# Transformer block on eight cores: one output projection chunk multiplied without splitting, and every engine's queue reordered

### What is the reference?

```python
x = _layernorm(x + _L0_attn_ref(x, ...), axis=-1)
x = _layernorm(x + _L0_xattn_ref(x, ctx_2048, ...), axis=-1)
x = _layernorm(x + _L0_ffn_ref(x, ...), axis=-1)

# _L0_attn_ref
w = jnp.exp(k)
y = jax.nn.sigmoid(q) * (jnp.cumsum(w * v, axis=1) / (jnp.cumsum(w, axis=1) + 1e-06))
u, g = jnp.split(y @ w_swiglu.T, 2, axis=-1)
return x + u * jax.nn.silu(g) @ w_out.T

# _L0_xattn_ref: 16 query heads for self, 16 for cross, 8 key and value heads each
q = _ln(_fp8_linear_pertensor(ln_out, wq, ...)); k = _ln(...); v = ...
core, xout = _gqa(q, k, v), _gqa(qx, kx, vx)
catq = _div_clamp_fp8(jnp.concatenate([core, xout], axis=-1), proj_smooth)
return jnp.einsum('bsi,oi->bso', catq, wproj) * (proj_in_scale * proj_w_scale)

# _L0_ffn_ref: softmax router, the top two of eight experts, rank 16 changes to W1 and W2
a = gelu_new(base_h1[:, None, :] + l1)
out = (a * combine[:, :, None]).sum(axis=1) @ W2 + ... + l2
```

### Which lines change?

Output projection chunk 1 leaves `SPLIT` and its three pieces of splitting work leave the ScalarE, VectorE and GpSimd queues; its matmuls take the loaded fp32 weights. The loading order, the split of low parts between VectorE and GpSimd, the banks of the projections and the order of nearly all calls of every engine are laid anew. Ten low halves were GpSimd's and seven are; two of the four rounding sums ahead of the projections and the first of the attention's go from VectorE to GpSimd; the copy of y for sequence 1 goes from ScalarE to VectorE and that of the context from VectorE to ScalarE.

```diff
-CHUNKS = [("qkv", 0), ("qkv", 1), ("q", 1), ("ug", 0), ("k", 0), ("vx", 0), ("out", 0), ("kx", 0), ("ug", 1), ("q", 0), ("ug", 2), ("ug",
+CHUNKS = [("qkv", 0), ("qkv", 1), ("k", 0), ("q", 1), ("ug", 0), ("vx", 0), ("out", 0), ("ug", 1), ("kx", 0), ("q", 0), ("ug", 2), ("ug",
...
-SPLIT = [("k", 0), ("q", 1), ("q", 0), ("k", 1), ("q", 2), ("v", 0), ("v", 1), ("q", 3), ("q", 4), ("q", 5), ("q", 6), ("proj", 1),
-    ("proj", 2), ("q", 7), ("proj", 3), ("proj", 5), ("proj", 4), ("proj", 7), ("proj", 6)]
+SPLIT = [("k", 0), ("q", 1), ("q", 0), ("k", 1), ("q", 2), ("v", 0), ("q", 3), ("v", 1), ("q", 4), ("q", 6), ("q", 5), ("q", 7), ("proj",
+    2), ("proj", 3), ("proj", 4), ("proj", 6), ("proj", 7), ("proj", 5)]
...
-    1)], "pool": [("v", 1, 1), ("q", 3, 1), ("q", 5, 0), ("q", 6, 1), ("proj", 1, 0), ("q", 7, 0), ("proj", 5, 0), ("proj", 5, 1),
-    ("proj", 7, 0), ("proj", 6, 1)]}
...
+    ("proj", 7, 1)], "pool": [("q", 2, 0), ("q", 3, 0), ("q", 6, 1), ("proj", 2, 0), ("q", 7, 1), ("proj", 2, 1), ("proj", 6, 0)]}
...
-CAT_SUMS = {"dve": [0, 1, 2, 3, 4, 5, 6, 7, 8, 9, 10, 11, 12, 13, 14, 15], "pool": []}
-FRONT_SUMS = {"dve": [(0, 0), (0, 1), (1, 0), (1, 1)], "pool": []}
...
+CAT_SUMS = {"dve": [1, 2, 3, 4, 5, 6, 7, 8, 9, 10, 11, 12, 13, 14, 15], "pool": [0]}
+FRONT_SUMS = {"dve": [(0, 0), (1, 0)], "pool": [(0, 1), (1, 1)]}
...
-FIRST_SLOT = 1
+FIRST_SLOT = 2
...
                 sp.dma_start(resid[:], a["x"]).then_inc(x_loaded, 16)
-                load_weights(sp, 0)
-                load_weights(sp, 1)
+                for n in range(0, 4):
+                    load_weights(sp, n)
                 sp.dma_start(ctx_in[:], a["ctx"]).then_inc(ctx_loaded, 16)
-                for n in range(2, 7):
+                for n in range(4, 8):
                     load_weights(sp, n)
                 sp.dma_start(vec[:], a["vec"]).then_inc(vec_loaded, 16)
...
                 head_root(pool, ("kx", 0, 0))
                 mixed_root_of(pool, 0)
-                split_low(pool, ("v", 1), 1)
+                split_low(pool, ("q", 2), 0)
+                split_low(pool, ("q", 3), 0)
                 head_root(pool, ("q", 0, 0))
...
-                split_low(pool, ("q", 3), 1)
...
-                split_low(pool, ("q", 5), 0)
...
-                split_low(pool, ("proj", 1), 0)
...
+                def keep_y(dve, t):
+                    wait_turned(dve, ("y", t))
+                    dve.tensor_copy(yt[:, t].rearrange("p c t -> p (c t)"), bank_of(("y", t))[:, 0:D]).then_inc(freed(("y", t)), 1)
```

More of the change, by code:

```diff
@@ L79 @@
[L79 to L83, removed]
-    ("q", 7, 1)], "pool": []}
@@ L793, in _ @@
                 project(pe, ("k", 0, 1))
                 project(pe, ("q", 0, 1))
+                score(pe, 1)
+                project(pe, ("vx", 1, 0))
                 turn_heads(pe, ("k", 1, 0))
-                turn_heads(pe, ("q", 2, 0))
+                project(pe, ("v", 0, 0))
                 project(pe, ("q", 3, 0))
-                score(pe, 1)
+                turn_heads(pe, ("q", 0, 1))
+                turn_heads(pe, ("kx", 1, 0))
                 project(pe, ("q", 1, 1))
-                project(pe, ("vx", 1, 0))
@@ L810, in _ @@
-                score(pe, 2)
+                turn_probs(pe, 1)
                 project(pe, ("q", 4, 0))
                 weigh(pe, 0)
-                turn_probs(pe, 1)
+                score(pe, 3)
                 turn_heads(pe, ("q", 3, 0))
-                score(pe, 3)
                 weigh(pe, 1)
                 project(pe, ("q", 5, 0))
+                project(pe, ("v", 0, 1))
+                score(pe, 4)
+                turn_heads(pe, ("q", 4, 0))
+                turn_probs(pe, 2)
@@ L840, in _ @@
                 project(pe, ("kx", 1, 1))
+                weigh(pe, 5)
+                project(pe, ("q", 7, 0))
+                score(pe, 8)
                 turn_probs(pe, 6)
-                project(pe, ("q", 7, 0))
-                weigh(pe, 5)
-                score(pe, 8)
                 turn_heads(pe, ("q", 6, 0))
                 project_out(pe, 0)
+                turn_probs(pe, 7)
+                turn_heads(pe, ("q", 3, 1))
+                weigh(pe, 6)
+                score(pe, 9)
@@ L858, in _ @@
                 score(pe, 10)
-                turn_heads(pe, ("q", 5, 1))
-                project_out(pe, 3)
-                turn_heads(pe, ("q", 4, 1))
+                project_out(pe, 2)
                 turn_probs(pe, 9)
                 weigh(pe, 8)
+                project_out(pe, 3)
                 score(pe, 11)
+                turn_heads(pe, ("q", 5, 1))
+                project(pe, ("q", 7, 1))
                 project_out(pe, 4)
+                weigh(pe, 9)
+                turn_probs(pe, 10)
@@ L931, in _ @@
                 change(pe, 5)
-                down(pe, 4)
                 expert_out(pe, 3)
-                down(pe, 5)
+                turn_choice(pe, 0)
+                change(pe, 6)
+                expert_out(pe, 4)
                 turn_mask(pe, 0, 1)
-                change(pe, 6)
                 plain(pe, 7)
                 base(pe, 7)
-                expert_out(pe, 4)
-                expert_out(pe, 5)
-                change(pe, 7)
+                down(pe, 5)
                 down(pe, 6)
                 plain(pe, 8)
+                change(pe, 7)
+                base(pe, 8)
+                expert_out(pe, 5)
                 turn_mask(pe, 1, 1)
-                base(pe, 8)
                 plain(pe, 9)
+                expert_out(pe, 6)
                 down(pe, 7)
-                base(pe, 9)
                 turn_weights(pe, 1)
                 change(pe, 8)
-                expert_out(pe, 6)
+                base(pe, 9)
+                expert_out(pe, 7)
+                down(pe, 8)
                 change(pe, 9)
@@ L1148, in _ @@
                 exp_k(act, 1)
+                keep_context(act)
                 exp_q(act, 1)
+                load_table(act, ACT.Silu)
                 keep_y(act, 0)
-                load_table(act, ACT.Silu)
                 gate(act, 0)
+                gate(act, 1)
                 split_high(act, ("k", 0))
-                gate(act, 1)
                 split_high(act, ("q", 1))
                 gate(act, 2)
+                gate(act, 3)
                 split_high(act, ("q", 0))
-                keep_y(act, 1)
-                gate(act, 3)
                 gate(act, 4)
@@ L1162, in _ @@
                 gate(act, 6)
+                gate(act, 7)
                 split_high(act, ("k", 1))
-                gate(act, 7)
                 gate(act, 8)
@@ L1187, in _ @@
                 scale_in(act, 1, 1)
+                head_apply(act, ("q", 2, 0))
                 head_apply(act, ("k", 1, 0))
-                head_apply(act, ("q", 2, 0))
+                exponent(act, 0)
+                split_high(act, ("q", 4))
                 head_apply(act, ("kx", 0, 1))
+                head_apply(act, ("kx", 1, 0))
+                head_apply(act, ("q", 0, 1))
                 keep_v(act, ("v", 0, 0))
-                exponent(act, 0)
-                head_apply(act, ("kx", 1, 0))
-                split_high(act, ("q", 4))
-                head_apply(act, ("q", 0, 1))
+                exponent(act, 1)
+                keep_heads(act, ("q", 0, 1))
+                split_high(act, ("q", 6))
+                keep_probs(act, 0)
                 split_high(act, ("q", 5))
-                split_high(act, ("q", 6))
-                keep_heads(act, ("q", 0, 1))
-                keep_probs(act, 0)
-                keep_v(act, ("vx", 1, 0))
-                exponent(act, 1)
                 keep_heads(act, ("k", 0, 1))
+                keep_v(act, ("v", 1, 0))
                 head_apply(act, ("q", 3, 0))
@@ L1443, in _ @@
                 normalise(pool, 5)
-                split_low(pool, ("q", 7), 0)
+                split_low(pool, ("proj", 2), 0)
+                split_low(pool, ("q", 7), 1)
                 normalise(pool, 6)
@@ L1845, in _ @@
                 weigh_values(dve, 0)
+                mean_of_squares(dve, 1, 0)
                 one_plus(dve, 0)
-                mean_of_squares(dve, 1, 0)
-                keep_context(dve)
+                mean_of_squares(dve, 1, 1)
                 denominator(dve, 0)
-                mean_of_squares(dve, 1, 1)
+                negate(dve, 1)
                 invert(dve, 0)
                 quotient(dve, 0)
-                negate(dve, 1)
                 weigh_values(dve, 1)
                 one_plus(dve, 1)
+                keep_v(dve, ("vx", 0, 0))
                 denominator(dve, 1)
+                hidden(dve, 0)
                 vectors(dve)
                 invert(dve, 1)
-                hidden(dve, 0)
+                hidden(dve, 1)
+                split_low(dve, ("k", 0), 0)
                 quotient(dve, 1)
+                split_low(dve, ("q", 1), 0)
+                hidden(dve, 2)
+                split_low(dve, ("k", 0), 1)
+                hidden(dve, 3)
```

(162 more changed lines are left out.)

378 lines of the change are left out of this document (176 added, 202 removed), and 16 rows, old and new, of tables (CHUNKS, PROJECTED, TURNS).

### Where does the old version spend its time?

The page is one execution under the profiler, slowest core; times in us unless marked ns, Lnnn a source line. Parts: engine busy times, 40 slices in busy tenths (PEclk is TensorE's granted clock), DMA queues, the critical chain, the costliest instruction groups (busy, mean ns, idle before and its releaser), DMA issues.

```text
span 184.4 us, 3841 instructions; the slowest of 8 cores (181.4 to 184.4 us)
## 1 busy us (share of the span) xinstructions
PE 173.7 (94%) x1094; PEld 147.3 (80%) x1094; DVE 150.1 (81%) x445; ACT 132.7 (72%) x396; POOL 92.2 (50%) x128
## 2 busy tenths in 40 slices
PE   6698999999999999899999999999999999999990
PEld 6364789998767856778886998999988899999970
DVE  0048786789899999999999999999998997784653
ACT  3262944498998999999999999999959733343220
POOL 3231030109658999896989792962331432522231
PEclk9999988899999999999999999999999999999997
DMA  7899993360055999503000860000710000000001
GB/s 129 267 316 304 339 337 113 116 231 0 0 209 164 278 313 288 235 0 117 0 0 0 213 248 1 0 0 4 245 44 4 0 0 4 0 0 5 0 0 57
DMA packets 6355, 21.12 MB, mean 115 GB/s; under 512 B 704, under 2 KB 1088, under 8 KB 6336
## 3 DMA queue, kind: packets, MB, share of 16 engines
q1 hardware_dynamic: 6336, 20.89, 35.9%
HBM read 20.62 MB, written 0.26 MB: 113 GB/s over the span
## 4 chain that ended last, share of the span: by engine, by line
PE 55%; POOL 15%; DMA 10%; DVE 6%; issue 6%; SPq 4%; ACT 2%; POOLq 0%; DVEq 0%; ACTq 0%
DMA raw<-in_ug 10%; PE p_last L626 9%; PE turn L356 7%; PE cum L592 7%; PE cum L608 6%; POOL head_rstd L1358 6%; PE region L548 5%; PE region L576 5%; POOL raw L1365 4%; SPq L303 3%; PE region L670 3%; PE region L697 2%; PE cum L709 2%; PE region L684 2%; PE region L560 2%
## 5 line engine op out<-in xcount | busy, mean ns | idle before, releaser
L1358 POOL TENSOR_TENSOR head_rstd<-head_rstd,half_neg 128x4 f32<-128x4 f32 x24 | 26.1, 1090 | 2.0
L1370 POOL TENSOR_TENSOR probs<-probs,precip 128x512 f32<-128x512 f32 x16 | 18.6, 1161 | 17.0 <-DVE precip L1685 17.0
L1078 ACT ACTIVATE probs<-cum,negmax 128x128 f32<-128x128 f32 x64 | 23.4, 418 | 0.7 <-DVE negmax L1680 0.4
L1060 ACT ACTIVATE qn<-region,head_shift,head_rstd 128x128 f32<-128x128 f32 x52 | 20.3, 529 | 1.6 <-DVE head_shift L1633 1.6
L548 PEld LDWEIGHTS region<-yt,raw 128*128 128x128 f32 x128 | 17.5, 210 | 1.7 <-DMA raw<-in_ug 0.8
L1392 POOL TENSOR_TENSOR part<-act,weight 128x128 f32<-128x128 f32 x16 | 7.6, 479 | 22.0 <-ACT act L1137 17.1
L548 PE MATMUL region<-yt,raw 128*128 128x128 f32 x128 | 18.0, 296 | 0.3 <-DMA raw<-in_ug 0.3
L1078 ACT ACTIVATION_READ_ACCUMULATOR probs<-cum,negmax 128x1 f32 x64 | 16.2, 258 | 0.0
L356 PE MATMUL turn<-ident,qn 128*128 128x128 f32 x96 | 14.2, 273 | 0.1
L356 PEld LDWEIGHTS turn<-ident,qn 128*128 128x128 f32 x96 | 11.4, 140 | 3.4 <-issue 1.9
L1365 POOL TENSOR_SCALAR raw<-raw,fold 128x512 f32<-128x512 f32 x5 | 10.1, 2024 | 5.0 <-ACT split_late_high L328 5.0
(11 more groups left out here) (234 smaller groups left out, 555.0 us busy)
## 6 DMA issues: line engine op xcount, KB each, us to landing
raw<-in_q SPq DMA_DIRECT2D x8, 512.0 KB, 6.8
raw<-in_proj SPq DMA_DIRECT2D x8, 512.0 KB, 13.1
raw<-in_ug SPq DMA_DIRECT2D x4, 512.0 KB, 16.1
raw<-in_w SPq DMA_DIRECT2D x4, 512.0 KB, 7.2
raw<-in_k SPq DMA_DIRECT2D x2, 512.0 KB, 15.1
raw<-in_vx SPq DMA_DIRECT2D x2, 512.0 KB, 9.2
raw<-in_out SPq DMA_DIRECT2D x2, 512.0 KB, 15.7
raw<-in_kx SPq DMA_DIRECT2D x2, 512.0 KB, 9.5
```

Source lines behind the costliest of these rows:

```text
L1060: done = act.activation(qn[:, NORM[item] % QN_RING, h, :], heads[:, h, :], ACT.Identity, bias=head_shift[:, n, h:h + 1], scale=head_rstd[: ...
L1078: done = act.activation(probs[:, n % 2, h, :], p_score[:, h, :], ACT.Exp, bias=negmax[:, n % 2, h:h + 1], accum_out=psums[:, n % 2, h:h + 1])
L1358: pool.tensor_tensor(rstd, rstd, half_neg[:, 0:UNIT], ALU.pow).then_inc(rooted, 1)
L1370: pool.tensor_tensor(probs[:, n % 2], probs[:, n % 2], precip[:, n % 2, :].unsqueeze(2).to_broadcast([P, UNIT, P]), ALU.mult).then_inc(p_n ...
```

### What were the times without the change?

| | before |
|---|---|
| median of 3 runs, us | 184.94 (184.68 to 187.75) |
| the profiled execution's time, us | 186.14 |
| its span on the slowest core, us | 184.4 |
| spans of the eight cores, us | 181.4 to 184.4 |
| TensorE busy in the span | 173.7 us, 94% |
| VectorE busy | 150.1 us, 81% |
| ScalarE busy | 132.7 us, 72% |
| GpSimd busy | 92.2 us, 50% |
| weights and inputs moved | 21.12 MB, 115 GB/s mean |

### What was predicted before the run?

Bounds: GpSimd, VectorE and ScalarE from about 40 to 78 us, then TensorE almost alone. From 184.9 us, plus 1.6 for TensorE's dearer units, minus 2.3 for GpSimd's relief, gave 184.2 us, range 181.3 to 187.0.

### What happened to the run time?

Change in run time: +2.1%.

The kernel takes 188.82 us (188.07 to 189.32, 6 runs) where the kernel before takes 185.0 us: a ratio of 1.0213, 95% interval 1.0187 to 1.0238, so 3.8 us slower. The profiled execution took 188.81 us and spans 187.1 us on its slowest core.

A forecast was written before the change was run, and what follows sets the result against it.

The forecast's parts named there:

- TensorE pays 1.56 us for the chunk as loaded: TensorE's stage from 78 us on: chunk 1's two units at 1.73 us in place of 0.95 add 1.56 us.
- The relief of GpSimd: Chain from about 40 to 78 us: low halves leave GpSimd's crowded stretch; 2 to 3 us come through, say 2.3.
- The chunks that gate the first 26 us: Start of the kernel: these chunks stay the same in number, so about 0 was expected.
- The other side: VectorE's fuller queue eats the relief; TensorE reaches 78 us no earlier and pays 1.6 us: 186.5 us, no separate chance.

### Why was the prediction wrong?

The time went up by 3.8 us where a fall of 0.7 us was forecast. The loss has three parts. The largest that one edit isolates, and the main cause, is the order of the loads against the new order of the splits. The new ScalarE queue asks for q chunk 4 at 59.5 us on the slowest core, where the old one came to it at 64.3 us, and the load wasn't moved with it: it landed at 61.7 us, ScalarE waited 2.23 us, and the core fell from 1.2 to 3.5 us behind a core that had its chunk at 58.3 us. With the loads alone put into the order in which they are asked for, the kernel took 187.44 us in place of 188.82, 0.95 of the 2.13 points of the ratio, and the spans of the cores, 183.3 to 187.1 us, closed to 183.8 to 185.7. The second part is the chunk multiplied as loaded: 1.1 us when done alone in the kernel before. The third is a wait of TensorE of 0.9 us that the new queue orders bring on every core.

Below, unit 0 to unit 15 stand for TensorE's scores of the 16 units of four heads, in the order in which it comes to them. TensorE has done the same work in both kernels when it comes to unit 7 and to unit 15, so the time between such marks can be compared.

Point by point:

- **TensorE pays 1.56 us for the chunk as loaded, in a stage that is its own.** Right in mechanism. Done alone in the kernel before it cost 1.1 us (ratio 1.0058, 1.0035 to 1.0081), less than said. But this stage, from unit 7 to unit 15, took 39.3 us before, 40.6 us with the chunk alone as loaded, and 41.6 us after the change, on all eight cores each time. The last 1.0 us wasn't in the sum: in the new order TensorE waits 0.9 us for ScalarE's exponentials ahead of unit 8.
- **The relief of GpSimd brings 2.3 us.** This step failed, and it is the one that gave the forecast its sign. GpSimd did leave the chain (15% to 1%), and from unit 0 to unit 7 a core that waits for no load took 39.4 us, where all took 41.4 before: 2.0 us less, 1.6 without a transposition of 0.44 us that the new order does ahead of unit 0. But all of it was lost ahead of unit 0. That unit started at 53.7 to 55.8 us, 54.6 in the mean, against 51.9 to 53.6 us, 52.5 in the mean, in the kernel before with the chunk as loaded (the same up to there, and at the full clock): 2.1 us later, 1.6 without the transposition. From 36 to 54 us TensorE was busy 17.0 of the 18 us on every core, with two waits of 0.5 us for VectorE, where it had been busy 17.9 on seven cores and 17.2 on the eighth. So the net at unit 7 is nothing on a core whose loads are in time, and a loss on the others. There was little to be had: between 60 and 80 us before, TensorE had been busy 19.1 of 20 us, ScalarE 19.2, VectorE 19.4 and GpSimd 18.5. For how nearly full VectorE and ScalarE were, the prediction took the window of 80 to 100 us, behind the stage it was about. Which of the calls that changed places gives the 1.6 us, and which loses them, no run isolates.
- **The chunks that gate the first 26 us are the same, so the loads bring about 0.** True of those 26 us, where the chunk that TensorE waits for landed at 26.28 us before and 26.25 us after. The term was missing for the loads behind them: it wasn't asked when each is needed in the new order. Q chunk 4 only went from place 21 to 22 of the list and landed 1.1 us later on the slowest core, but its split is asked for 4.8 us earlier. With the old queues of work and the chunk landing at 61.8 us, no time was lost on it. Q chunks 6 and 5 went from places 19 and 23 to 26 and 27; nothing waited for them in the changed kernel, but with q chunk 4 alone moved up three places chunk 6 was the next to be waited for, 2.04 us, and the kernel took 188.51 us. The term is worth about 1.8 us by the ratios (0.95 points of 185 us).
- **The other side: VectorE eats the relief, so that TensorE gets nowhere earlier and pays its 1.6 us, 186.5 us.** Right about the side, and right that TensorE came no earlier to the stage that is its own. It was short by the loads and by the wait of 0.9 us.

What the rest of the loss is: with the loads in time the kernel is 1.0118 of the one before. The chunk as loaded accounts for 0.58 points of that if it costs what it cost in the kernel before. The other 0.6 points, some 1.1 us, are left to the new queue orders by subtraction, and the 1.0 us more from unit 7 to unit 15 agree with that; no edit isolated them. With the loads in time and the chunk split again the kernel took 188.19 us, 0.75 us more than without splitting it, with VectorE's share of the chain at 21% in place of 8%: TensorE's saving turned into waits. So in the new order splitting the chunk gains nothing, and in the old one it gains 1.1 us. Whether another place for the three splitting pieces would do better wasn't tried, nor which call of which queue causes the wait.

### What carries over to other kernels?

A load list is read against the times at which the consumers ask, chunk by chunk, also behind the start of the kernel, and again whenever the order of the consumers changes: here a load that went back by one place became 2.2 us late, as its split was asked for 4.8 us earlier. Such a wait costs nothing on a core that loads fast, and the metric is the slowest core. When the spans of the cores spread wider after a change, compare a slow and a fast core of the same execution first. Then take marks at which the main engine has done the same work in both kernels, and compare the times between them: here each of the stages behind unit 0 agreed within 0.2 us on all cores that wait for no load, so that a gain of 2.0 us and a loss of 2.3 us could be told apart where the totals hide both. And an engine that leads a chain in which the others are over 95% busy is worth little by itself: price its relief by the idle time that the main engine has in that stage.

### What did the runs show of the hardware?

The same program loaded at different speeds on neighbouring cores. With all loads issued at nearly the same time (54.9 us on core 4, 54.0 us on core 5), q chunk 4 took 6.8 us to land on core 4 and 4.0 us on core 5. In the profiled execution each of the pairs 0 and 1, 2 and 3, 4 and 5, 6 and 7 had the even core slow (186.0, 186.0, 187.1 and 186.4 us) and the odd one faster (183.6, 184.7, 183.9, 183.3); in other executions the odd core was the slow one. The Trainium skill, "HBM Reference", section "Specifications (TRN2)", says that two cores share the bandwidth of one domain and get about 358 GB/s each when both stream. Both cores stayed below that here, with 306 GB/s on core 4 and 326 GB/s on core 5 between 60 and 70 us; that these two are the two of a domain, no run here shows.

TensorE's clock fell in a long wait. With all q chunks loaded ahead of kx chunk 1, which is asked for at 56 us, TensorE waited 9.0 us for it. The windows of that kernel (the column behind POOL is the granted clock):

```profile
core 7: us, PE busy (x) PEld busy (x) DVE busy (x) ACT busy (x) POOL busy (x), PEclk, DMA share, GB/s
50.00:60.00 10.00, 5.91 (x30) 4.07 (x30) 7.76 (x19) 9.40 (x30) 5.42 (x8) 0.92 0.69 223
60.00:70.00 10.00, 4.59 (x12) 2.43 (x13) 0.94 (x3) 0.00 (x0) 0.09 (x1) 0.56 0.96 277
```

The mean of 0.56 is between the full level of 2.4 GHz and the half of 1.2 GHz and near the lower one. It cost little: from the first to the second score unit that core took 15.8 us where a core of the changed kernel took 4.9, 10.9 us more, and 10.7 of them are the two waits for kx and vx. In the changed kernel TensorE stood idle for 1.8 us between 60 and 80 us on core 4, and the granted clock stayed at 1.00.
